# Scale rows by two small DMAs, inputs laid out by partition, fewer warming products

## The chip, the cores and the metric

The kernel runs on one core of one Trainium2 chip. Its engines work beside each other, each through its own list of instructions, and wait for one another on semaphores: TensorE (PE) does the matrix products, VectorE (DVE) and ScalarE (ACT) the elementwise work, GpSimd (POOL) small columns, SyncE (SP) issues the DMAs. The metric is device time in microseconds of one execution. Times count from the start of the profiled span unless said otherwise.

## The reference

`x` is 2048 x 256, `adj` 2048 x 2048, all float32. A layer norm with a relu, six graph layers with the same adjacency matrix, a residual; then a second layer norm, one graph layer with a degree-normed adjacency, and another residual:

```python
h = maximum(layernorm(x), 0)
z = h
for W in (W1, W2, W3, W4, W5, W6):     # 256>128>128>64>128>128>256
    z = relu(adj @ (z @ W))
x = x + z
h = maximum(layernorm(x), 0)
adj_hat = adj + eye(2048)
d = adj_hat.sum(axis=1) ** -0.5
x = x + relu((d[:, None] * adj_hat * d[None, :]) @ h @ W7)
```

Both `adj` and its transpose are handed to the kernel.

## The kernel before

Nodes stand in 16 chunks of 128, and in four groups ("banks") of 512 columns. Activations are kept with the features on the partitions, so `adj @ z` is a product of a chunk of z (128x128) with a 128x512 piece of the transposed matrix, summed over 16 chunks into one of the four banks of `acc`.

**The load stage.** SP loads chunk after chunk of the transpose (1 MB each) into a ring of four slots (`load_columns`, L237). For each chunk c:

- ScalarE takes absolute values as bf16 and sums them along the row (`column_sums`, L352, 1.9 us), and later writes the high half of the scaled chunk as float16 (`high_halves`, L359).
- GpSimd turns the row sum of a chunk into a power of two `ainv` and its reciprocal `ascale` with five tiny operations (`column_scale`, L300 to L304); VectorE does so for the last two chunks (L567 to L570).
- VectorE writes the low half (`low_halves`, L584, 2.35 us).
- TensorE does layer 1 in f32 straight on the ring (`columns`, L934), beside the layer norm's transposes (L914), the first small products `first_z` (L928) and row sums of the absolute values (L957).

SP loads chunk c only when TensorE is through with chunk c-4 and its low half is written (L254, L255), since they share a slot. The last two chunks are treated bank by bank (`last_columns`), so that VectorE can scale bank 0 (`evacuate`, L615) and TensorE can start layer 2's small products (`small_a`, L1026) while banks 2 and 3 are still being summed.

**The scales' row.** `evacuate` multiplies a bank by `tabrow`, the `ainv` of all 2048 columns, the same on every partition. But `ainv` is computed as a column, one value per partition. Before, each group of four chunks was spread by: VectorE writes four diagonal matrices (`diagonals`, L592, in the tile that later holds W7), TensorE multiplies them with ones (`tab_rows`, L967), ScalarE copies the bank out to `tabrow` (`tab_copy`, L365). The diagonals of group 0 stand ahead of low half 5, of group 1 ahead of low half 7, of group 2 ahead of low half 11; those of group 3 follow the column scale of the last chunk. W7's load waits for the last of these products (L257).

**The later stages.** Layers 2 to 6 and the last layer are products of the float16 halves, three for each piece (L986 to L988; two for the narrow layers, L1012 and L1015). TensorE's order is written out by hand.

**The start.** Before the first x has come, TensorE does products of ones with ones (`keep_warm`, L901): 8, then 2, then 3, between the first transposes and small products. The first chunk of the adjacency is loaded in two halves (L241 left, L242 right).

Of the kernel before, what the change touches and what calls it, by code (L numbers as in the profile page):

```python
# [23 lines left out]
P = 128  # L24
# [18 lines left out]
def adjacency_net(nc, x, adj, adj_t, w1, w2, w3, w4, w5, w6, w7, out):  # L43
    N, D = x.shape
    NC = N // P
    H = w1.shape[1]
    Q = w3.shape[1]
# [6 lines left out]
    x_v = x.rearrange("(c p) f -> p c f", p=P)  # L54
    out_v = out.rearrange("(c p) f -> p c f", p=P)

    with ExitStack() as ctx:
# [17 lines left out]
        eyeb = sb("eyeb", [P, P], BF16)  # L75
# [59 lines left out]
        diag = w7s[:, :, :].bitcast(BF16)  # L135
# [55 lines left out]
        diag_ready = sem("diag_ready")  # L191
        tab_mm = sem("tab_mm")
        tab_ready = sem("tab_ready")
# [32 lines left out]
        W_LOADS = 5  # L226
        TAB_BANK = (0, 1, 0, 1)
# [3 lines left out]
        def _(sp):  # L231
            def load_x(p):
                a, b = (0, pieces[1][1]) if p == 0 else pieces[p + 1]
                sp.dma_start(xs[:, a:b, :], x_v[:, a:b, :]).then_inc(x_in[p], 16)
# [5 lines left out]
            sp.dma_start(W1, w1.rearrange("(h p) n -> p h n", p=P)).then_inc(w_first, 16)  # L240
# [6 lines left out]
            for dst, src in ((W2, w2), (W3, w3), (W5, w5), (W4[0:Q, :], w4), (W4[Q:P, :], w4)):  # L247
                sp.dma_start(dst, src).then_inc(w_in, 16)
# [88 lines left out]
        def _(act):  # L337
# [33 lines left out]
            for c in range(NC - 1):  # L371
# [6 lines left out]
                if c == 1:  # L378
                    act.wait_ge(w_in, 16 * W_LOADS)
                    nc.scalar.activation(absw, wts[:, 2 * P:5 * P + Q], ACT.Abs).then_inc(absw_done, 1)  # L380
                if c == 8:
                    tab_copy(0)
                    tab_copy(1)
                if c == NC - 3:
                    tab_copy(2)
            high_halves(NC - 1)
            tab_copy(3)
# [112 lines left out]
        def _(dve):  # L500
# [25 lines left out]
            nc.vector.tensor_copy(eyeb[:, :], eye[:, :]).then_inc(eyes, 1)  # L526
# [168 lines left out]
            for c in range(NC - 2):  # L695
                if c == 5:
                    diagonals(0)
                    hT_taken(4)
                if c == 7:
                    diagonals(1)  # L700
                if c == 9:
                    hT_taken(5)
                if c == 11:
                    diagonals(2)
# [10 lines left out]
            dve.wait_ge(tab_ready, 1)  # L715
            evacuate(1, 0, True)
            column_scale(NC - 1)
            diagonals(3)
            own_maxima()
            dve.wait_ge(tab_ready, 2)  # L720
# [3 lines left out]
            dve.wait_ge(tab_ready, 3)  # L724
# [3 lines left out]
            dve.wait_ge(tab_ready, 4)  # L728
# [168 lines left out]
        def _(pe):  # L897
# [5 lines left out]
            def transposes(p):  # L903
# [5 lines left out]
                if p == 5:  # L909
                    pe.wait_ge(tab_ready, 2)  # L910
# [49 lines left out]

            def tab_rows(g):

                pe.wait_ge(diag_ready, g + 1)
                pe.wait_ge(hT_done, 5 if g < 2 else 6)
                if g == 3:
# [259 lines left out]
```

## Time and profile before

| | |
|---|---|
| median of 3 runs | 380.19 us (380.18 to 381.0) |
| the profiled execution: its own time | 379.74 us |
| its span, first to last instruction | 377.9 us |
| TensorE busy | 370.0 us (98%) |
| VectorE, ScalarE busy | 152.1 and 150.2 us (40% each) |
| GpSimd busy | 44.9 us (12%) |
| read from and written to DRAM | 36.41 and 2.10 MB |
| mean granted TensorE clock | 0.999 |

Span and own time differ by 1.8 us, which lie around the instructions. Shares are averages over stages with different limits: the load stage lasts to 83.8 us, the layers behind it the rest. An f32 product runs in two parts, so one of them is two instructions in the trace. The end of a matmul is modelled, and a few matmul records are missing; where starts follow closely, the distance of the starts is the better measure.

### The profile page before, as it was taken

What the parts mean: (1) busy time and instruction counts of PE and PEld (TensorE: products, weight loads), DVE (VectorE), ACT (ScalarE), POOL (GpSimd) and SP (SyncE); (2) the same over time, 40 slices, a digit from 0 to 9 for tenths busy, and PEclk for the clock granted to TensorE, in tenths of its full rate; (3) what the DMA queues carried; (4) which work ended last, traced back from release to release, by engine and by line L of the source; (5) the groups of instructions that cost most, each with busy time, mean ns of one, the idle gap of its engine ahead of it and who ended that gap; (6) DMA issues with size and microseconds to landing.
All of it is one profiled execution on the core that took longest, in us unless ns stands there. A gap on an engine that the chain in (4) does not pass through costs nothing.

```text
span 377.9 us, 5004 instructions
## 1 busy us (share of the span) xinstructions
PE 370.0 (98%) x1858; PEld 188.4 (50%) x1860; DVE 152.1 (40%) x335; ACT 150.2 (40%) x185; POOL 44.9 (12%) x100
## 2 busy tenths in 40 slices
PE   7999999999999999999999999999999999999995
PEld 6554545365555445444454444544555555555552
DVE  2688998698111132321151541055653311311112
ACT  2899899960443253433320000123134420411401
POOL 2435755200000000000003001011101000000000
PEclk9999999999999999999999999999999999999999
DMA  7996676415345565334000000000000010010101
GB/s 227 385 322 232 232 254 232 173 29 222 110 150 186 222 232 215 114 125 188 18 2 0 0 0 2 0 0 2 1 0 0 3 55 2 0 55 2 55 2 56
DMA packets 10323, 38.77 MB, mean 103 GB/s; under 512 B 960, under 2 KB 6080, under 8 KB 6336
## 3 DMA queue, kind: packets, MB, share of 16 engines
q1 hardware_dynamic: 10304, 38.51, 28.4%
q8 instruction: 13, 0.21, 0.2%
q14 instruction: 6, 0.05, 0.0%
HBM read 36.41 MB, written 2.10 MB: 102 GB/s over the span
## 4 chain that ended last, share of the span: by engine, by line
PE 77%; ACT 8%; DVE 4%; DMA 4%; issue 4%; POOL 3%; SPq 1%; DVEq 0%; ACTq 0%
PE acc L986 18%; PE acc L988 18%; PE acc L987 18%; PE acc L1012 6%; DMA ring<-in_adj_t 4%; PE acc L1015 3%; ACT at_hi L359 3%; PE acc L1026 3%; ACT at_lo L352 3%; PE acc L934 1%; DVE at_lo L584 1%; PE acc L1063 1%; PE work L1046 1%; PE work L1159 1%; POOL colz L300 1%
## 5 line engine op out<-in xcount | busy, mean ns | idle before, releaser
L986 PE MATMUL acc<-at_lo,z_hi 128*128 128x512 f16 (+1 forms) x256 | 97.0, 379 | 0.0
L987 PE MATMUL acc<-at_hi,z_lo 128*128 128x512 f16 (+1 forms) x256 | 97.0, 379 | 0.0
L988 PE MATMUL acc<-at_hi,z_hi 128*128 128x512 f16 (+1 forms) x256 | 97.0, 379 | 0.0
L584 DVE SCALAR_TENSOR_TENSOR at_lo<-ring,ascale,at_hi 128x2048 f16<-128x2048 f32 x16 | 37.5, 2347 | 7.2 <-ACT at_hi L359 7.0
L988 PEld LDWEIGHTS acc<-at_hi,z_hi 128*128 128x128 f16 x256 | 25.0, 98 | 30.2
L986 PEld LDWEIGHTS acc<-at_lo,z_hi 128*128 128x128 f16 x256 | 25.2, 98 | 28.1 <-issue 0.7
L987 PEld LDWEIGHTS acc<-at_hi,z_lo 128*128 128x128 f16 x256 | 25.0, 98 | 27.9 <-issue 0.3
L359 ACT ACTIVATE at_hi<-ring,ascale 128x2048 f16<-128x2048 f32 x16 | 31.8, 1992 | 2.2 <-POOL ascale L304 2.2
L1012 PE MATMUL acc<-at_hi,z_hi 128*128 128x512 f16 x128 | 30.8, 380 | 0.0
L409 ACT ACTIVATE ring<-ring 128x2048 f32<-128x2048 f32 x16 | 30.4, 1901 | 0.2 <-DMA ring<-in_adj 0.2
L934 PE MATMUL acc<-ring,z_lo 128*128 128x512 f32 x64 | 29.4, 597 | 0.8 <-DMA ring<-in_adj_t 0.6
L934 PE MATMUL acc<-ring,z_hi 128*128 128x512 f32 x64 | 29.1, 599 | 0.2 <-DMA ring<-in_adj_t 0.2
L352 ACT ACTIVATE at_lo<-ring 128x2048 bf16<-128x2048 f32 x14 | 26.6, 1902 | 4.3 <-DMA ring<-in_adj_t 4.2
L402 ACT ACTIVATE z_hi<-acc,mm 128x512 f16<-128x512 f32 (+1 forms) x12 | 7.4, 616 | 43.3 <-PE acc L1026 36.1
L615 DVE SCALAR_TENSOR_TENSOR zT<-acc,tabrow 128x512 f32<-128x512 f32 (+1 forms) x12 | 8.3, 689 | 40.5 <-PE acc L988 40.0
L986 PE MATMUL acc<-at_lo,ring 128*128 128x512 f16 x64 | 24.3, 379 | 0.0
L987 PE MATMUL acc<-at_hi,ring 128*128 128x512 f16 x64 | 24.3, 379 | 0.0
L988 PE MATMUL acc<-at_hi,ring 128*128 128x512 f16 x64 | 24.3, 379 | 0.0
L1012 PEld LDWEIGHTS acc<-at_hi,z_hi 128*128 128x128 f16 x128 | 12.0, 100 | 15.6 <-issue 4.6
L934 PEld LDWEIGHTS acc<-ring,z_lo 128*128 128x128 f32 x64 | 11.6, 190 | 13.4 <-issue 11.3
L934 PEld LDWEIGHTS acc<-ring,z_hi 128*128 128x128 f32 x64 | 11.5, 190 | 13.1 <-issue 11.9
L402 ACT ACTIVATE z_hi<-work,mm 128x512 f32 x4 | 2.8, 688 | 35.4 <-PE work L1051 35.4
(192 smaller groups left out, 404.0 us busy)
## 6 DMA issues: line engine op xcount, KB each, us to landing
ring<-in_adj SPq DMA_DIRECT2D x16, 1024.0 KB, 4.8
ring<-in_adj_t SPq DMA_DIRECT2D x15, 1024.0 KB, 4.8
xs<-in_x SPq DMA_DIRECT2D x3, 512.0 KB, 10.7
out<-xs SPq DMA_DIRECT2D x3, 512.0 KB, 2.9
ring<-in_adj_t SPq DMA_DIRECT2D x2, 512.0 KB, 6.6
xs<-in_x SPq DMA_DIRECT2D x2, 256.0 KB, 5.2
w7s<-in_L_gnn_W SPq DMA_DIRECT2D x1, 256.0 KB, 3.1
out<-xs SPq DMA_DIRECT2D x1, 256.0 KB, 2.1
```

The costliest lines, as they stand in the source:

```text
L352: nc.scalar.activation(abs_of(c), ring[:, c % CG, :], ACT.Abs, accum_out=rowsum[:, c:c + 1]).then_inc(abs_done, 1)
L359: nc.scalar.activation(at_hi[:, c, :], ring[:, c % CG, :], ACT.Copy, scale=ascale[:, c:c + 1]).then_inc(a_hi, 1)
L402: nc.scalar.activation(z_hi[:, l % 2, bass.ds(it * CG, CG), 0:width], z_bank(l, it, width), ACT.Copy, scale=mm[:, l + 1:l + 2]).then_inc(z ...
L409: nc.scalar.activation(again[b % 2], again[b % 2], ACT.Copy, accum_out=degree[:, b:b + 1]).then_inc(deg_row, 1)
L584: nc.vector.scalar_tensor_tensor(out=at_lo[:, c, :], in0=ring[:, c % CG, :], scalar=ascale[:, c:c + 1], in1=at_hi[:, c, :], op0=ALU.mult, ...
L934: return nc.tensor.matmul(acc[:, it * IT:(it + 1) * IT], z1_of(c), ring[:, c % CG, it * IT:(it + 1) * IT], start=c == 0, stop=c == NC - 1)
L986: nc.tensor.matmul(out_, zh, b, start=first, stop=False)
L987: nc.tensor.matmul(out_, zl, a, start=False, stop=False)
L988: return nc.tensor.matmul(out_, zh, a, start=False, stop=last)
L1012: nc.tensor.matmul(out_, z_hi[:, (l - 1) % 2, j, :], at_hi[:, j, i], start=j == 0, stop=False)
L1015: done = nc.tensor.matmul(out_[half, :], z_hi[:, (l - 1) % 2, j, 0:Q], at_lo[:, j, i], start=False, stop=j >= NC - 2)
L1026: last = nc.tensor.matmul(acc[:, bass.ds(it * IT + c * width, width)], zT[:, c * P:(c + 1) * P], w, start=True, stop=True)
```

## The change

- `diagonals`, `tab_rows` and `tab_copy` are gone, with their waits. VectorE casts four columns of `ainv` to bf16 (`tab_scales`) at the same places. SP writes them to a DRAM tensor `ainv_rows` with a DMA that turns 128x4 into four rows (`tab_rows_out`, elements of 2 bytes), waits until it has landed, and loads 512 values back onto all 128 partitions (`tab_rows_in`). The out-DMAs of groups 0, 1, 2 stand behind the loads of chunks 8, 10, 14, the in-DMAs behind those of 9, 11, 15; group 3 follows behind all of them. `evacuate` now waits for the in-DMA.
- x is handed over as 128 x 16 x 256, so that a partition's rows lie together: runs of 2 or 4 KB in place of 1 KB. The small weights are one array of 128 rows: W1 one run of 1 KB for each partition in place of two of 512 bytes, the others in one DMA in place of five. W7 likewise.
- Warming products: 6, 1 and 2 in place of 8, 2 and 3.
- A cast of the identity to bf16 at the start and TensorE's wait for `tab_ready` before the last transposes are gone.

```diff
-        eyeb = sb("eyeb", [P, P], BF16)
+        ainvb = sb("ainvb", [P, NC], BF16)
+        rows = nc.dram_tensor("ainv_rows", (NC, P), BF16, kind="Internal").ap()
...
-            sp.dma_start(W1, w1.rearrange("(h p) n -> p h n", p=P)).then_inc(w_first, 16)
+            sp.dma_start(wts[:, 0:2 * P], weights[:, 0:2 * P]).then_inc(w_first, 16)
...
-            for dst, src in ((W2, w2), (W3, w3), (W5, w5), (W4[0:Q, :], w4), (W4[Q:P, :], w4)):
-                sp.dma_start(dst, src).then_inc(w_in, 16)
+            sp.dma_start(wts[:, 2 * P:5 * P + Q], weights[:, 2 * P:5 * P + Q]).then_inc(w_in, 16)
...
+            def tab_rows_out(g):
+
+                c = slice(g * CG, (g + 1) * CG)
+                sp.wait_ge(tab_cast, g + 1)
+                sp.dma_start(rows[c, :].rearrange("c p -> p c"), ainvb[:, c],
+                             allow_slow_non_contiguous=True).then_inc(tab_out, 16)
+
+            def tab_rows_in(g):
+
+                sp.wait_ge(tab_out, 16 * (g + 1))
+                sp.dma_start(tabrow[:, g * IT:(g + 1) * IT],
+                             rows[g * CG:(g + 1) * CG, :].rearrange("c p -> (c p)").unsqueeze(0).to_broadcast(
+                                 [P, IT])).then_inc(tab_in[g], 16)
+
             for c in range(CG, NC):
                 sp.wait_ge(l1_mm, c - CG + 1)
                 sp.wait_ge(a_lo, c - CG + 1)
                 load_columns(c)
-            sp.wait_ge(tab_mm, G)
-            sp.dma_start(w7s[:, :, :], w7.rearrange("(h p) n -> p h n", p=P)).then_inc(w_late, 16)
+                if c in (8, 10, 14):
+                    tab_rows_out({8: 0, 10: 1, 14: 2}[c])
+                if c in (9, 11, 15):
+                    tab_rows_in({9: 0, 11: 1, 15: 2}[c])
+            tab_rows_out(3)
+            tab_rows_in(3)
+            sp.dma_start(w7s[:, :, :], w7).then_inc(w_late, 16)
...
-            def tab_copy(g):
-
-                act.wait_ge(tab_mm, g + 1)
-                nc.scalar.activation(tabrow[:, g * IT:(g + 1) * IT], work[:, TAB_BANK[g], :],
-                                     ACT.Copy).then_inc(tab_ready, 1)
...
-            def diagonals(g):
+            def tab_scales(g):
 
                 dve.wait_ge(a_scale, (g + 1) * CG)
-                if g >= 2:
-                    dve.wait_ge(tab_mm, g - 1)
-                nc.vector.tensor_tensor(diag[:, g % 2, :].rearrange("p (c n) -> p c n", c=CG),
-                                        eyeb[:, :].unsqueeze(1).to_broadcast([P, CG, P]),
-                                        ainv[:, g * CG:(g + 1) * CG].unsqueeze(2).to_broadcast([P, CG, P]),
-                                        ALU.mult).then_inc(diag_ready, 1)
+                nc.vector.tensor_copy(ainvb[:, g * CG:(g + 1) * CG], ainv[:, g * CG:(g + 1) * CG]).then_inc(tab_cast, 1)
...
-            dve.wait_ge(tab_ready, 4)
+            dve.wait_ge(tab_in[3], 16)
             evacuate(1, 3, True)
...
-            keep_warm(8, 0)
+            keep_warm(6, 0)
             transposes(0)
-            keep_warm(2, 2)
+            keep_warm(1, 2)
             first_z(0)
             transposes(1)
-            keep_warm(3, 2)
+            keep_warm(2, 2)
```

SP's list of DMAs from the loads of chunks 4 onward to W7's, before (`ring` is a slot for a chunk):

```order
L237 DMA ring<-in_adj_t 128x2048 x12
L258 DMA w7s<-in_L_gnn_W 128x2x256
L264 DMA ring<-in_adj 128x2048 x16
```

and now:

```order
L234 DMA ring<-in_adj_t 128x2048 x5
L253 DMA ainv_rows<-ainvb 128x4x1
L234 DMA ring<-in_adj_t 128x2048
L259 DMA tabrow<-ainv_rows 128x512
L234 DMA ring<-in_adj_t 128x2048
L253 DMA ainv_rows<-ainvb 128x4x1
L234 DMA ring<-in_adj_t 128x2048
L259 DMA tabrow<-ainv_rows 128x512
L234 DMA ring<-in_adj_t 128x2048 x3
L253 DMA ainv_rows<-ainvb 128x4x1
L234 DMA ring<-in_adj_t 128x2048
L259 DMA tabrow<-ainv_rows 128x512
```

The third out-DMA stands between the loads of chunk 14 and of chunk 15; the fourth pair follows behind these rows.

VectorE's list before, from the scaling of z of the last piece to the scaling of bank 0 (`w7s` holds the diagonals, `at_lo` the low halves 10 to 13):

```order
L558 TENSOR_SCALAR z_lo<-work,rstd 128x128 x4
L584 SCALAR_TENSOR_TENSOR at_lo<-ring,ascale,at_hi 128x2048
L592 TENSOR_TENSOR w7s<-eyeb,ainv 128x512
L584 SCALAR_TENSOR_TENSOR at_lo<-ring,ascale,at_hi 128x2048 x2
L567 TENSOR_SCALAR colz<-rowsum 128x1
L568 TENSOR_SCALAR ainv<-colz 128x1
L570 RECIPROCAL ascale<-ainv 128x1
L584 SCALAR_TENSOR_TENSOR at_lo<-ring,ascale,at_hi 128x2048
L615 SCALAR_TENSOR_TENSOR zT<-acc,tabrow 128x512
```

and now:

```order
L560 TENSOR_SCALAR z_lo<-work,rstd 128x128 x4
L586 SCALAR_TENSOR_TENSOR at_lo<-ring,ascale,at_hi 128x2048
L592 CAST ainvb<-ainv 128x4
L586 SCALAR_TENSOR_TENSOR at_lo<-ring,ascale,at_hi 128x2048 x2
L569 TENSOR_SCALAR colz<-rowsum 128x1
L570 TENSOR_SCALAR ainv<-colz 128x1
L572 RECIPROCAL ascale<-ainv 128x1
L586 SCALAR_TENSOR_TENSOR at_lo<-ring,ascale,at_hi 128x2048
L612 SCALAR_TENSOR_TENSOR zT<-acc,tabrow 128x512
```

The order is kept; the 128x512 product with the identity has become a cast of 128x4, between the low halves of chunks 10 and 11.

## Rows read from the trace of the kernel before

**Rows 1.** The page: the chain that ended last, shares by engine.

```profile
PE 77%; ACT 8%; DVE 4%; DMA 4%; issue 4%; POOL 3%; SPq 1%; DVEq 0%; ACTq 0%
```

**Rows 2.** Busy time by stage: length, five engines, clock, DMA share, GB/s.

```profile
7.80:12.90 5.10, 4.77 (x18) 2.27 (x17) 2.02 (x8) 2.02 (x3) 1.04 (x4) 1.00 1.04 403
12.90:64.40 51.50, 51.34 (x219) 26.88 (x222) 43.60 (x75) 49.71 (x42) 27.10 (x63) 1.00 0.76 268
64.40:83.80 19.40, 18.51 (x73) 8.93 (x74) 15.23 (x24) 14.82 (x14) 4.20 (x10) 1.00 0.35 122
83.80:377.90 294.10, 289.57 (x1518) 144.75 (x1516) 88.41 (x217) 81.61 (x125) 10.43 (x13) 1.00 0.18 65
```

**Rows 3.** Timeline, TensorE, end of load stage: start, length, instruction, idle before.

```profile
71.13 3.70 PE L934 MATMUL acc<-ring,z_lo 128*128 128x512 f32 x8 [0.63 <-DMA ring<-in_adj_t]
75.68 1.16 PE L1026 MATMUL acc<-wts,zT 128*128 128x128 f32 x8 [0.21 <-DVE zT L615]
...
78.40 0.38 PE L967 MATMUL work<-w7s,onesb 128*128 128x512 bf16 x1
78.61 1.88 PE L934 MATMUL acc<-ring,z_lo 128*128 128x512 f32 x4
...
83.83 0.38 PE L986 MATMUL acc<-at_lo,z_hi 128*128 128x512 f16 x1
```

**Rows 4.** Timeline, TensorE, from the start to chunk 1.

```profile
1.96 3.70 PE L901 MATMUL work<-ones 128*128 128x128 f32 x16 [1.96 <-POOL mirror L280]
...
5.72 0.61 PE L901 MATMUL work<-ones 128*128 128x128 f32 x4
...
7.79 3.68 PE L934 MATMUL acc<-ring,z_hi 128*128 128x512 f32 x8
...
12.09 0.66 PE L914 MATMUL work<-eye,z_hi 128*128 128x128 f32 x4 [0.17 <-DVE z_hi L548]
12.90 3.70 PE L934 MATMUL acc<-ring,z_hi 128*128 128x512 f32 x8 [0.16 <-DMA ring<-in_adj_t]
```

**Rows 5.** Line L241, load of chunk 0's left half: issue and landing.

```profile
L241 SPq DMA_DIRECT2D ring<-in_adj_t x1: 459/459/459, 1.7 to 1.7; - x1
...
DMA to landing us min/median/max: 5.9/5.9/5.9
```

**Rows 6.** Line L237 from 66 to 67.5 us, load of chunk 15.

```profile
L237 SPq DMA_DIRECT2D ring<-in_adj_t x1: 328/328/328, 66.3 to 66.3; - x1
...
DMA to landing us min/median/max: 4.8/4.8/4.8
```

**Rows 7.** Timeline, VectorE, from 59 to 85 us.

```profile
59.98 1.12 DVE L558 TENSOR_SCALAR z_lo<-work,rstd 128x128 f32<-128x128 f32 x4 [1.74 <-PE work L928]
...
63.29 0.68 DVE L592 TENSOR_TENSOR w7s<-eyeb,ainv 128x512 bf16<-128x512 bf16 x1
...
74.94 0.68 DVE L615 SCALAR_TENSOR_TENSOR zT<-acc,tabrow 128x512 f32<-128x512 f32 x1
...
76.11 0.69 DVE L592 TENSOR_TENSOR w7s<-eyeb,ainv 128x512 bf16<-128x512 bf16 x1
...
84.09 0.69 DVE L615 SCALAR_TENSOR_TENSOR zT<-acc,tabrow 128x512 f32<-128x512 f32 x1 [0.44 <-PE acc L1026]
```

**Rows 8.** Timeline, ScalarE, from 51 to 67 us.

```profile
51.02 1.06 ACT L365 ACTIVATE tabrow<-work 128x512 bf16<-128x512 f32 x2
...
66.86 2.00 ACT L359 ACTIVATE at_hi<-ring,ascale 128x2048 f16<-128x2048 f32 x1 [1.53 <-POOL ascale L304]
```

**Rows 9.** Timeline, GpSimd, at 64 us.

```profile
64.13 2.16 POOL L302 TENSOR_TENSOR colz<-colk,colz 128x1 f32<-128x1 f32 x1
```

**Rows 10.** Busy time of two stretches; the last two columns are DMA.

```profile
14.00:16.00 2.00, 2.00 (x6) 0.81 (x5) 1.71 (x8) 2.00 (x4) 0.81 (x4) 1.00 1.06 361
60.00:64.00 4.00, 4.00 (x24) 1.48 (x22) 4.00 (x7) 4.00 (x4) 2.31 (x2) 1.00 0.55 227
```

**Rows 11.** DMA issues: operation, count, size, median us from issue to landing.

```profile
out<-xs SPq DMA_DIRECT2D x2, 128.0 KB, 2.0
```

More of the change, by code:

```diff
@@ L40, with adjacency_net @@
 ONE_BIT = 2.0 ** 23 + 1.0
[L43 to L47, printed above, removed]
+def adjacency_net(nc, x, adj, adj_t, weights, w6, w7, out):
+    N = adj.shape[0]
+    NC, D = x.shape[1:]
+    H = P
+    Q = weights.shape[1] - 5 * P
     IT = 512
@@ L190, in adjacency_net @@
         redm_done = sem("redm_done")
-        diag_ready = sem("diag_ready")
-        tab_mm = sem("tab_mm")
-        tab_ready = sem("tab_ready")
+        tab_cast = sem("tab_cast")
+        tab_out = sem("tab_out")
+        tab_in = [sem(f"tab_in{g}") for g in range(G)]
         z_mm = sem("z_mm")
@@ L233, in load_x @@
                 a, b = (0, pieces[1][1]) if p == 0 else pieces[p + 1]
-                sp.dma_start(xs[:, a:b, :], x_v[:, a:b, :]).then_inc(x_in[p], 16)
+                sp.dma_start(xs[:, a:b, :], x[:, a:b, :]).then_inc(x_in[p], 16)
             def load_columns(c):
@@ L696, in _ @@
                 if c == 5:
-                    diagonals(0)
+                    tab_scales(0)
                     hT_taken(4)
                 if c == 7:
-                    diagonals(1)
+                    tab_scales(1)
                 if c == 9:
@@ L703, in _ @@
                 if c == 11:
-                    diagonals(2)
+                    tab_scales(2)
                 if c == 2:
@@ L714, in _ @@
                     column_scale(NC - 2)
-            dve.wait_ge(tab_ready, 1)
+            dve.wait_ge(tab_in[0], 16)
             evacuate(1, 0, True)
             column_scale(NC - 1)
-            diagonals(3)
+            tab_scales(3)
             own_maxima()
-            dve.wait_ge(tab_ready, 2)
+            dve.wait_ge(tab_in[1], 16)
             evacuate(1, 1, True)
@@ L723, in _ @@
             low_halves(NC - 2)
-            dve.wait_ge(tab_ready, 3)
+            dve.wait_ge(tab_in[2], 16)
             evacuate(1, 2, True)
@@ L959, in row_sums @@
                 last.then_inc(r_mm, 1)
[L961 to L965, printed above, removed]
-                    pe.wait_ge(tab_ready, 2)
-                nc.tensor.matmul(work[:, TAB_BANK[g], :], onesb[:, :], diag[:, g % 2, :], start=True,
-                                 stop=True).then_inc(tab_mm, 1)
             def weight_norm_products():
@@ L1216, with across @@
     nc = _bacc.Bacc("TRN2", target_bir_lowering=False, num_devices=1)
-    arrays, args = {}, []
-    for name in _INS:
-        a = _np.ascontiguousarray(inputs["adj"].T if name == "adj_t" else inputs[name])
-        arrays[f"in_{name}"] = a
-        args.append(nc.dram_tensor(f"in_{name}", a.shape, _mybir.dt.from_np(a.dtype), kind="ExternalInput").ap())
-    out = nc.dram_tensor("out", arrays["in_x"].shape, _mybir.dt.float32, kind="ExternalOutput").ap()
+    a = {name: _np.asarray(value) for name, value in inputs.items()}
+    rows, half = a["x"].shape[0] // P, a["L0_gnn_W1"].shape[0] // P
+    def across(w, parts):
+        return w.reshape(parts, P, -1).transpose(1, 0, 2)
+    w4 = a["L0_gnn_W4"]
+    laid_out = {
+        "x": across(a["x"], rows),
+        "adj": a["adj"],
+        "adj_t": a["adj"].T,
+        "weights": _np.concatenate([across(a["L0_gnn_W1"], half).reshape(P, -1), a["L0_gnn_W2"], a["L0_gnn_W3"],
+                                    a["L0_gnn_W5"], _np.concatenate([w4, w4], axis=0)], axis=1),
+        "w6": a["L0_gnn_W6"],
+        "w7": across(a["L1_gnn_W"], half),
+    }
+    arrays, args = {}, []
+    for name, value in laid_out.items():
+        arrays[f"in_{name}"] = _np.ascontiguousarray(value)
+        args.append(nc.dram_tensor(f"in_{name}", value.shape, _mybir.dt.from_np(value.dtype),
+                                   kind="ExternalInput").ap())
+    out = nc.dram_tensor("out", a["x"].shape, _mybir.dt.float32, kind="ExternalOutput").ap()
     adjacency_net(nc, *args, out)
```

20 lines of the change are left out of this document (1 added, 19 removed).

## The prediction

> **What bounds the kernel now.** I read the page's chain first: TensorE holds 77% of it [rows 1]. It is an average, so next come the busy times by stage [rows 2]. From 83.8 us to the end TensorE is busy 289.57 of 294.10 us; the change touches nothing there, so this stage keeps its length. From 12.9 to 64.4 us, while the adjacency matrix comes in, TensorE is busy 51.34 of 51.50 us: it sets the pace, though ScalarE is nearly as full (49.71). Between 64.4 and 83.8 us it stands still for 0.9 us. So the change can move only the moment at which the stage of layers 2 and later starts, 83.83 us [rows 3], and everything behind it moves with it.
>
> Then the places where TensorE waits. At the start: its first f32 product on adjacency data stands at 7.79 us [rows 4], just behind the landing of the left half of chunk 0, issued at 1.7 and landed 5.9 later, at 7.6 [rows 5]; ahead of that, only warming and small products. It waits 0.17 before 12.09 and 0.16 before 12.90 (DMA, chunk 1) [rows 4]; the ends of matmuls are modelled late, so the true gaps are larger. At the end: 0.63 before 71.13 for the load of chunk 15, and 0.21 before 75.68 for the scaling of bank 0 by VectorE [rows 3]. The load of chunk 15 is issued at 66.3 and lands in 4.8 [rows 6]; it waits for the low half of chunk 11, which stands in VectorE's queue behind the scaling of z at 59.98, another low half and the diagonals at 63.29 [rows 7]. The scaling at 74.94 [rows 7] hangs on a longer chain: ScalarE's high half of chunk 12 at 66.86 waited 1.53 us for GpSimd's column scale [rows 8], one of whose tiny operations took 2.16 us at 64.13 [rows 9], until a low half on VectorE was over.
>
> **The start.** Four of thirteen warming products go. The first eight (16 instructions) take 3.70 us [rows 4], so two fewer end about 0.9 earlier; all of them stand before 7.79 us, and what follows waits for the left half at 7.6 in either kernel. Worth by itself: 0. Its cover is the load; its risk is the clock (rivals). The loads themselves: the 16 DMA engines are fully busy from 7.8 to 12.9 (share 1.04) [rows 2], so cost per packet counts. In a stretch with only 8 KB packets a busy share of 0.55 moves 227 GB/s, which is 413 at full share; in one with many 1 KB packets 1.06 moves 361, or 341 [rows 10]. For 1 KB on one engine that is 16 x 1024/413 = 40 ns against 48: at least 8 ns for every packet saved. Ahead of chunk 1's landing the two first loads of x and that of W1 lose 128 packets each: 384 x 8 / 16 = 0.2 us. Bounds: 0 (the stretch before 7.8 is limited by latency, not packets) and -0.7 (both gaps at 12.09 and 12.90 gone, at twice the idle time shown). I take -0.2. The five weight loads made into one, and the later x, land where TensorE has no wait: 0, hidden behind 51 us of products.
>
> **TensorE loses four products.** Each spread of scales is a bf16 128x512 product; 78.40 to 78.61 is one, 0.22 us [rows 3]. Three stand before 71.13, so TensorE would come there 0.65 earlier; but it waits there for chunk 15, so this counts only as far as that load is earlier. The fourth stands behind: -0.2 on the path.
>
> **Chunk 15's load.** Its releaser moves by two terms. The scaling of z follows TensorE's products for piece 5 [rows 7], ahead of which two spreads are gone: -0.4. The diagonals, 0.68 us at 63.29 [rows 7], become a cast of 128x4, an element on each partition for every 128 before: between 0 and 0.68; I charge 0.15, since its size is nearly nothing and only a start-up is left: -0.5. Issue of the load: 0.9 earlier, and 0.2 more from the start. Against it: between the loads of 14 and 15 the new scattering DMA now goes through the same queue. It moves 512 elements of 2 bytes each, 32 on each engine. No row shows such packets. From below: 8 ns each (the packet overhead above), 0.3 us; from above: as much as a whole 1 KB packet, 48 ns, 1.5 us. I take 0.4, nearer the overhead, as two bytes carry nothing else. Its issue stands directly behind load 14 and its cast is made before low half 11, so SP does not wait for it. Chunk 15 then lands about 0.7 earlier, at 70.4.
>
> The Trainium skill speaks against this: DMA: Bandwidth & Descriptors, Rules for kernel authors, says that a strided last dimension becomes one descriptor per element, and its Specifications that transfers under 512 B cost a read-modify-write. No run here shows it; if it doubled the upper bound, the sum would lose its gain.
>
> **The chain to bank 0.** ScalarE loses two copies, 1.06 us at 51.02 [rows 8], and comes earlier to everything behind; GpSimd's five operations for chunk 12 still have to find gaps between VectorE's low halves 10 and 11, and the 0.68 between them, where the diagonals stood, is now almost closed, but low half 11 ends 0.9 earlier. GpSimd is released by that end, after which some of its short operations remain: I take 0.6 of the 0.9, bounds 0 and -1.5 (the whole ScalarE wait). High half 12, sums 14, high half 13, low half 13, scaling of bank 0 follow back to back: 75.68 becomes 75.1. With the start's 0.2 it is 74.9. From chunk 15 the products before it take 75.68 - 0.21 - 71.13 = 4.3 us or less, so 70.4 gives 74.7: bank 0 is late last, by 0.2 us, and the load close behind.
>
> **Sum.** -0.2 (start) -0.6 (bank 0) -0.2 (fourth spread) = -1.0 us. The profiled execution has a span of 377.9 and its own time 379.74, hence 378.7; the median of the runs shown is 380.19, 0.45 above that execution, so on its scale 379.2.
>
> What the new way adds beside this is a chain for the last four scales: cast, a DMA to DRAM, SP's wait, a DMA back. Nothing stands behind SP's waits except loads that come ready later; behind the last one stands w7's load, which nothing reads in this stage. VectorE reads the last quarter of the row at 84.09 and the scales are ready at 76.11 now [rows 7], about 75.5 then. A 128 KB DMA on an idle queue lands in 2.0, a 1 MB load in 4.8 [rows 6, 11]. At 2.0 to 2.8 each, with two issues of 0.5, it is there by 80 to 81.5: hidden, with 1.5 us or more to spare.
>
> **Rivals.**
> 1. The gain is swallowed: GpSimd's operations, now without the gap of the diagonals, come out at 66.6 as before, and the wait at 75.68 stays. Left: 0.2 to 0.4 us, 379.9. For it: the 2.16 us operation [rows 9] shows how one missed gap costs a whole low half. Against: the low halves themselves come earlier.
> 2. The scattering DMA is dear. With x us for its packets chunk 15 lands at 70.0 + x; it replaces bank 0 as the last wait from x = 0.6, has eaten the gain at 1.6, and makes the kernel slower by over 0.3% from 2.7 (0.09 us for each 2 byte packet on an engine). At 1.5, the upper bound above: 380.1; at 3.5: 382.1. For it: nothing in the trace is so small. Against: the overhead that larger packets show is 8 ns.
> 3. The clock rises late: slower. 16 warming instructions in 3.70 us (0.22 apart) are at the lower of the two levels, 1.2 GHz; 4 in 0.61 from 5.72 on at 2.4 GHz [rows 4]: the rise came after 3.5 us of unbroken work. With two products fewer, which end 0.9 earlier, TensorE may stand still for some tenths before its first transposes, and with four fewer, once the clock is up, for up to 0.8 us before the left half lands. If the rise then slips past the products on chunk 0, these take up to twice their 3.4 us. The existing gaps before chunk 1 take up under 1: +1.5 to +3 on the start, 380.8 to 382.2. It decides as soon as the rise comes later than about 9 us, when over a third of chunk 0 has run slowly and the gaps are used up. Against: six of the eight products ahead of the rise stay, and other small products come forward into the freed time. The Trainium skill (TensorE: Matmul & The Clock Gate, What's actually happening) has the gate follow how busy the array has lately been; by that rule these gaps are what counts, and the trace, with its single rise after unbroken work, agrees as far as it goes.
> 4. The last quarter of the row comes after 83.3: each DMA would have to take over 3.5 us on a queue that is idle. Price: the excess, 1 us or so, 380.2.
>
> **Chances.** Forecast 62%, with its own range 378.3 to 379.8 (start 0 to -0.7, bank 0 -0.3 to -1.0). Rival 1 15%, rival 2 10%, rival 3 9%, rival 4 4%. About 0.3%, 1.14 us, is what a measurement of this kernel can tell from no change: 379.05 and 381.33. The forecast's middle lies just inside; a good half of its weight, somewhat over 0.4 in all with larger gains of the GpSimd chain, lies below. Rivals 1 and 4, most of 2 and part of 3 lie inside. Slower: the dear end of 2, most of 3 and a little of 4, 12%. The range for 8 in 10 is 378.2 to 380.9.
>
> **What the new profile would show.** TensorE's product on chunk 0 at about 7.6, chunk 1 at 12.7; no bf16 128x512 product in the load stage; chunk 15's products at about 70.4; bank 0's first small product at 75.1; the first product of layer 2 at 82.8; from there to the end 294.1 us. The four small DMAs to DRAM in 2 to 3 us when alone. The forecast is wrong if the first products of 512 columns are 0.87 us apart (clock), if the load behind a scattering DMA takes over 6 us (dear packets), or if VectorE waits for a DMA before its last scaling.

## The result, and the profile after

The changed kernel takes 430.7 us (426.51 to 432.8, 6 runs) beside 380.24 us (379.89 to 381.0, 6 runs) of the kernel before on the same chip: ratio 1.1304, 95% interval 1.1244 to 1.1365. It is slower by 50.5 us; the prediction had it 1 us faster, with 380.9 as the upper end. The profiled execution took 427.33 us with a span of 425.3.

Three parts of the page of the kernel after: TensorE's totals, the chain that ended last by engine, and the two groups of small DMAs (operation, count, KB, median us from issue to landing).

```profile
PE 379.8 (89%) x1848; PEld 190.9 (45%) x1848; DVE 150.4 (35%) x334; ACT 148.3 (35%) x181; POOL 36.8 (9%) x100
...
PE 67%; DMA 21%; DVE 4%; ACT 4%; issue 2%; SPq 1%; DVEq 0%; POOL 0%; ACTq 0%
...
tabrow<-ainv_rows SPq DMA_DIRECT2D x4, 128.0 KB, 5.0
...
ainv_rows<-ainvb SPq DMA_DIRECT2D x4, 1.0 KB, 18.5
```

In the chain DMA goes from 4% [rows 1] to 21%. The last row points at the cause: four DMAs of 1 KB land 18.5 us after their issue in the median (13.8 to 20.4).

What waits for it, by the view of waits of the kernel after (engine, line, releaser: us in total, times, longest):

```profile
PE acc L929 <- DMA ring<-in_adj_t: 32.9, 4, 14.3
```

Before, TensorE's only such waits in this part were 0.63 and the small ones at the start [rows 3, 4]. Here are the four in TensorE's timeline, the first product of layer 2, and the wait before the last bank's small products (start, length, instruction, idle time before it):

```profile
58.55 5.89 PE L929 MATMUL acc<-ring,z_lo 128*128 128x512 f32 x8 [9.30 <-DMA ring<-in_adj_t]
...
76.94 5.23 PE L929 MATMUL acc<-ring,z_lo 128*128 128x512 f32 x8 [6.41 <-DMA ring<-in_adj_t]
...
85.96 5.37 PE L929 MATMUL acc<-ring,z_lo 128*128 128x512 f32 x8 [2.81 <-DMA ring<-in_adj_t]
...
108.12 6.70 PE L929 MATMUL acc<-ring,z_lo 128*128 128x512 f32 x8 [14.33 <-DMA ring<-in_adj_t]
...
123.23 0.38 PE L972 MATMUL acc<-at_lo,z_hi 128*128 128x512 f16 x1
...
130.19 2.07 PE L1012 MATMUL acc<-wts,zT 128*128 128x128 f32 x8 [5.50 <-DVE zT L612]
```

SP's own timeline says how (its columns are the same; the lengths are those of the issue):

```profile
37.40 0.43 SPq L253 DMA_DIRECT2D ainv_rows<-ainvb  x1
40.48 0.34 SPq L234 DMA_DIRECT2D ring<-in_adj_t  x1
54.54 0.33 SPq L259 DMA_DIRECT2D tabrow<-ainv_rows  x1
54.96 0.38 SPq L234 DMA_DIRECT2D ring<-in_adj_t  x1
55.40 0.42 SPq L253 DMA_DIRECT2D ainv_rows<-ainvb  x1
55.91 1.01 SPq L234 DMA_DIRECT2D ring<-in_adj_t  x1
75.26 0.33 SPq L259 DMA_DIRECT2D tabrow<-ainv_rows  x1
75.68 7.92 SPq L234 DMA_DIRECT2D ring<-in_adj_t  x3
83.65 0.43 SPq L253 DMA_DIRECT2D ainv_rows<-ainvb  x1
89.73 0.33 SPq L234 DMA_DIRECT2D ring<-in_adj_t  x1
```

The out-DMAs ahead of loads do two things. The load issued behind one does not land before it: chunk 9's load, issued at 40.48, lands 18.0 us later, at 58.5, and TensorE starts at 58.55; chunk 11's takes 21.0 and chunk 15's 18.3, against 4.8 for the same load before [rows 6]. And the load behind SP's wait isn't issued at all: chunk 10's goes out at 54.96 and those of chunks 12 to 14 at 75.68 and after, each time when the in-DMA has gone.

The last chain stands alone in the queue, so it shows the price itself (chain of waits of the kernel after, from 90 to 132 us: start, length, what):

```profile
111.68 13.80 DMA ainv_rows<-ainvb
...
125.50 3.92 DMA tabrow<-ainv_rows
...
129.44 0.70 DVE zT L612
...
130.19 1.86 PE acc L1012 x7
```

Busy times of six stretches of the kernel after; the columns are those of [rows 2]:

```profile
49.00:58.50 9.50, 0.25 (x1) 0.00 (x0) 2.08 (x11) 0.00 (x0) 0.00 (x0) 0.70 0.76 72
58.50:70.40 11.90, 11.85 (x40) 6.53 (x40) 5.84 (x3) 7.79 (x6) 3.06 (x11) 0.81 1.13 144
93.50:108.10 14.60, 0.29 (x1) 0.00 (x0) 2.68 (x4) 1.34 (x1) 0.00 (x0) 0.62 0.74 72
112.00:114.00 2.00, 2.00 (x3) 0.71 (x3) 0.00 (x0) 1.89 (x1) 0.00 (x0) 0.50 0.13 1
114.00:125.00 11.00, 10.69 (x52) 5.66 (x50) 6.76 (x12) 2.06 (x3) 0.37 (x1) 0.99 0.01 1
130.20:425.30 295.10, 290.52 (x1510) 145.25 (x1510) 87.69 (x216) 80.88 (x124) 10.42 (x13) 0.99 0.18 65
```

Look at the last two columns. Of the DMA issued at 111.68 the engines are busy with a share of 0.13 for 2 us and with 0.01 for the 11 us that follow: its packets are gone at once, and what takes the time is the landing. Where 8 KB packets of a load are behind such a DMA (49 to 58.5, 93.5 to 108.1) the engines count as busy at 0.76 and 0.74, yet move 72 GB/s, where 0.55 moved 227 before [rows 10]: they seem to hold packets that don't get on. And the granted clock falls to 0.5 (1.2 GHz, the lower of its two levels) in the 2 us at 112, when TensorE has come out of its wait of 14.33 us, and is 0.81 on average behind the wait of 9.30.

The account closes on two numbers. The span grows by 425.3 - 377.9 = 47.4 us. TensorE was busy 370.0 us before and is 379.8 after: 9.8 more, although the four spreads and four warming products are gone, so it is the lower clock (the 64 instructions `ring,z_lo`, two for each product, have a mean of 745 ns after, 38.0 us busy in all; before it was 597 ns and 29.4). Its idle time grows from 7.9 to 45.5, 37.6 more: 32.9 + 5.5 in the five waits, less what it waited before. Not all of it lies ahead of layer 2, whose first product stands at 123.23, 39.4 later than the 83.83 of [rows 3]. The other 8.0 us come behind it: the wait of 5.50 before the last bank's small products, and the lower clock behind that wait. Those small products stood here before (TensorE's timeline):

```profile
85.12 1.05 PE L1026 MATMUL acc<-wts,zT 128*128 128x128 f32 x8
```

From there to the end it was 377.9 - 85.12 = 292.8 us, and it is 295.1 from 130.20 after; the clock granted from 130.19 to 134.6 is 0.50.

### The profile page after: what moved, and what is told of

It is laid out like the page before. It is cut to its first block, busy times and chain, and to the rows that moved or that the text cites. A ratio compares the mean times of both kernels' runs of the same rounds, so it can differ in the third digit from the quotient of the medians.

```text
span 425.3 us, 4975 instructions
## 1 busy us (share of the span) xinstructions
PE 379.8 (89%) x1848; PEld 190.9 (45%) x1848; DVE 150.4 (35%) x334; ACT 148.3 (35%) x181; POOL 36.8 (9%) x100
## 4 chain that ended last, share of the span: by engine, by line
PE 67%; DMA 21%; DVE 4%; ACT 4%; issue 2%; SPq 1%; DVEq 0%; POOL 0%; ACTq 0%
PE acc L972 16%; PE acc L973 16%; PE acc L974 16%; DMA ainv_rows<-ainvb 12%; DMA ring<-in_adj_t 8%; PE acc L998 5%; PE acc L1001 3%; PE acc L1012 2%; ACT at_hi L374 2%; DVE at_lo L586 2%; ACT at_lo L367 1%; PE acc L1049 1%; PE work L1032 1%; DMA tabrow<-ainv_rows 1%; PE work L1141 1%
## 5 line engine op out<-in xcount | busy, mean ns | idle before, releaser
L929 PE MATMUL acc<-ring,z_lo 128*128 128x512 f32 x64 | 38.0, 745 | 32.9 <-DMA ring<-in_adj_t 32.9
L586 DVE SCALAR_TENSOR_TENSOR at_lo<-ring,ascale,at_hi 128x2048 f16<-128x2048 f32 x16 | 37.6, 2349 | 30.9 <-ACT at_hi L374 30.8
L929 PEld LDWEIGHTS acc<-ring,z_lo 128*128 128x128 f32 x64 | 14.6, 241 | 52.1 <-DMA ring<-in_adj_t 31.9
L446 ACT ACTIVATE ring<-xs,nbias,rstd 128x256 f32<-128x256 f32 x16 | 8.3, 588 | 20.4 <-DVE nbias L842 20.4
```

The source lines that it names most:

```text
L446: return nc.scalar.activation(dst, xs[:, k:k + 1, :], ACT.Relu, scale=r[:, k:k + 1], bias=n[:, k:k + 1])
L586: nc.vector.scalar_tensor_tensor(out=at_lo[:, c, :], in0=ring[:, c % CG, :], scalar=ascale[:, c:c + 1], in1=at_hi[:, c, :], op0=ALU.mult, ...
L929: return nc.tensor.matmul(acc[:, it * IT:(it + 1) * IT], z1_of(c), ring[:, c % CG, it * IT:(it + 1) * IT], start=c == 0, stop=c == NC - 1)
```

## Experiments

Every run below that is a version of this kernel was timed beside the kernel before on the same chip.

**1. `m_shapes`: the DMA's price by itself.** Theory: what costs is 2 byte writes that lie next to each other in DRAM. Rivals: the number of elements; the byte count of one; the ordering of SP's queue.

```diff
+landed(sp.dma_start(packed2.rearrange("c p -> p c"), s2, ...))                  # as in the changed kernel
+landed(sp.dma_start(near2[:, :, 0:1].rearrange("c p k -> p c k"), s2, ...))     # 64 B apart
+landed(sp.dma_start(packed4.rearrange("c p -> p c"), s4, ...))                  # 4 B each
+landed(sp.dma_start(one2.rearrange("c p -> p c"), s2[:, 0:1], ...))             # 128 only
+landed(sp.dma_start(runs8, s2))                                                 # 8 B runs, packed
+landed(sp.dma_start(far8[:, 0:4], s2))                                          # 8 B runs, 512 B apart
+landed(sp.dma_start(spots[...], s2, ...))                                       # to on-chip memory
+sp.dma_start(packed2 ..., s2); landed(sp.dma_start(load, adj[...]))             # 1 MB load behind
+act.dma_start(load, adj[...])                     # 1 MB load on ScalarE's queue, beside a packed one
```

> A kernel with nothing but DMAs, one after the other, each waited for and each twice (the graph network is left out, the output is zeros). In the changed kernel the 512 packets of 2 bytes leave the engines within about a microsecond, yet the DMA lands 13.8 us after its issue. Theory C (count): every short write to DRAM takes a turn of its own in the memory, 12 us / 512 = 23 ns, wherever it goes. Then 512 writes of 2 bytes land in about 14 us packed, 64 bytes apart and 512 bytes apart; 512 writes of 4 bytes as well; 128 writes of 2 or of 8 bytes in 2 + 3 = 5 us. Theory A (address): only writes that fall into the same short stretch of DRAM wait for each other. Then packed 2 byte ones take 14, those 512 bytes apart about 2.5, 128 of 8 bytes packed somewhere between 3 and 6, and 8 bytes 512 apart 2.2. Theory E (engine): the packet itself is slow wherever it ends; then 512 writes of 2 bytes into on-chip memory take 14 too, where A and C have about 2.5. 128 writes of 512 bytes: about 2.2 by all. The load of 1 MB behind a packed scatter: 13 to 19 us by all that let the queue stand still, 5 if only the semaphore is late; the same load from ScalarE's queue beside the scatter tells whether a second queue escapes (5 us) or not (about 15).

DMA issues of this run (operation, count, KB, median us to landing):

```profile
load<-in_adj ACTq DMA_DIRECT2D x1, 1024.0 KB, 16.2
...
packed<-s SPq DMA_DIRECT2D x4, 1.0 KB, 14.3
far<-s SPq DMA_DIRECT2D x4, 1.0 KB, 1.6
...
near<-s SPq DMA_DIRECT2D x2, 1.0 KB, 1.9
packed<-s SPq DMA_DIRECT2D x2, 2.0 KB, 9.0
one<-s SPq DMA_DIRECT2D x2, 0.2 KB, 16.1
spots<-s SPq DMA_DIRECT2D x2, 1.0 KB, 2.1
```

The same 512 elements of 2 bytes take 14.3 us packed and 1.9 us with 64 bytes between them, so neither the count nor the size of an element is the price. A quarter of the elements, packed in 256 bytes, is no cheaper (16.1). 128 runs of 8 bytes took 3.4 packed and 1.4 with 512 bytes between them (`far` in the rows mixes these with 2 byte elements at 1.8). To on-chip memory the elements take 2.1, 512 bytes apart on each partition; `m_steps` below has them 4 bytes apart there, and the time is the same. A 1 MB load alone took 4.9; right behind a packed DMA on SP's queue 17.9; and from ScalarE's queue, issued at the same moment as a packed one on SP's, 16.2: the hold-up isn't the order of one queue. The Trainium skill (DMA: Bandwidth & Descriptors, Issuing engines are not separate DMA queues) says that DMAs of all issuing engines run on the same 16 DMA engines; with 16.2 this run agrees.

**2. `m_steps`: how near is near.**

```diff
+landed(sp.dma_start(apart(k), s2[:, :].unsqueeze(2), ...))     # k: 4, 8, 16, 32, 64 B apart
+landed(sp.dma_start(runs16, wide[:, 0:8]))                     # 128 runs of 16 B, packed
+landed(sp.dma_start(spots[:, 0:8:2]..., s2[:, :]..., ...))      # to on-chip memory, 4 B apart
+sp.dma_start(apart(32), ...); landed(sp.dma_start(load, adj[...]))   # 1 MB load behind
```

> DMAs alone again (the graph network is left out, the output is zeros), each waited for and twice. The first such run fits a landing of about 1.5 us plus 0.4 us for every write that falls into the same 64 bytes of DRAM: 32 writes in each 14 to 16 us, 16 writes 9.0, 8 writes (runs of 8 bytes) 3.4, one write 1.9. Theory L (line): 512 writes of 2 bytes, placed 4, 8, 16, 32, 64 bytes apart, have 16, 8, 4, 2, 1 writes in 64 bytes and land in 8.5, 5, 3.3, 2.5, 1.9 us; 128 runs of 16, 32 and 64 bytes in 3.0, 2.3 and 1.5 us. Rival R (region): what counts is how many bytes the whole scatter spans; then 4 bytes apart (2 KB) 9, 8 bytes apart 6, and the curve need not halve; a span of 16 KB at 32 apart would already be 1.9. 512 writes of 2 bytes 4 apart into on-chip memory: 2.1 by both. A 1 MB load behind the scatter 64 bytes apart: at most 6.5 us, where it was 17.9 behind the packed one.

DMA issues of this run:

```profile
load<-in_adj SPq DMA_DIRECT2D x1, 1024.0 KB, 5.7
apart64b<-s SPq DMA_DIRECT2D x3, 1.0 KB, 2.1
apart4b<-s SPq DMA_DIRECT2D x2, 1.0 KB, 9.7
apart8b<-s SPq DMA_DIRECT2D x2, 1.0 KB, 3.2
apart16b<-s SPq DMA_DIRECT2D x2, 1.0 KB, 2.3
apart32b<-s SPq DMA_DIRECT2D x2, 1.0 KB, 1.9
runs<-wide SPq DMA_DIRECT2D x2, 2.0 KB, 1.4
...
spots<-s SPq DMA_DIRECT2D x2, 1.0 KB, 2.1
```

Put the two runs together by the number of separate writes that fall into 64 bytes: 32 writes 13.7 to 17.3 us; 16 writes 8.3 to 9.9 (2 byte elements 4 apart, and 4 byte elements packed); 8 writes 2.8 to 3.9 (2 byte elements 8 apart, and runs of 8 bytes); 4 writes 1.4 to 2.5; 2 or 1 write 1.4 to 2.1. Different counts (512, 128), sizes (2, 4, 8 bytes) and extents (256 bytes to 4 KB) go together by this count. From 16 to 8 the price falls by more than half, which was not expected, and 4 writes cost less than expected (16 byte runs 1.4 for 3.0). At a distance of 4 bytes the scatter takes 9.7 to DRAM and 2.1 to on-chip memory. A 1 MB load right behind the scatter 64 bytes apart takes 5.7, where it took 17.9 behind the packed one. That it is 64 bytes, and not 32 or 128, is only the measure chosen here; the runs don't settle it.

**3. `k_spread`: the packed spread alone**, on the kernel before (inputs, loads and warming untouched). Edit: the change's `tab_rows_out`, `tab_rows_in` and `tab_scales` in place of `diagonals`, `tab_rows` and `tab_copy`.

> The kernel before with the new spread of the scales alone (the packed 2 byte scatter); inputs and 8, 2, 3 warming products as before. The inputs and the warming moved nothing that could be measured, so all of the loss should be here: 427 to 433. If part of the loss comes from a meeting with the new inputs: clearly below 427.

The profiled execution takes 431.62 us (span 429.8, mean granted clock 0.943), and a second one 439.24 (0.937); before is 380.31. TensorE waits 36.2 us in 5 places for loads, and VectorE 8.0 once for `tabrow`. The spread by itself has the whole loss, as far as two executions show it.

**4. `k_inputs_warm`, `k_inputs`, `k_warm`: the change without the spread**, and its two halves.

```diff
-sp.dma_start(xs[:, a:b, :], x_v[:, a:b, :])            +sp.dma_start(xs[:, a:b, :], x[:, a:b, :])
-for dst, src in ((W2, w2), ...): sp.dma_start(...)     +sp.dma_start(wts[:, 2 * P:5 * P + Q], weights[...])
-keep_warm(8, 0) ... (2, 2) ... (3, 2)                  +keep_warm(6, 0) ... (1, 2) ... (2, 2)
```

> The kernel before with everything of the change except the spread: inputs laid out by partition and 6, 1, 2 warming products; diagonals, products and copies as before. In the changed kernel the first product on chunk 0 stands at 7.15 (before 7.79) and chunk 1's at 12.23 (12.90), and up to 45.55 (46.22) TensorE is 0.67 us early. Theory S: the start keeps its gain to the end: 380.24 - 0.65 = 379.6. Rival: the early gain is lost at the load of chunk 15 or in the chain to bank 0: 380.2.

> The kernel before with the inputs laid out by partition alone; warming 8, 2, 3 as before. If the loads set the start, as the prediction had it, this has the whole 0.65 us: 379.6, first product on chunk 0 at 7.15. If the warming products stood in the way, first product at 7.6 to 7.8 and 380.0 to 380.2.

> The kernel before with 6, 1, 2 warming products alone. If the loads set the start: first product on chunk 0 at 7.7, 380.2. If the warming products did: up to 0.5 us earlier, 379.7. If the clock rises later with fewer of them, up to 382.

Both edits: 380.0 us, ratio 0.9992 (0.9982 to 1.0003). Inputs alone: 380.36, 1.0005 (0.9995 to 1.0014). Warming alone: 379.92, 1.0001 (0.999 to 1.0012), with a mean granted clock of 0.998. None can be told from no change, and the 379.6 expected of the first two isn't borne out. The first product on chunk 0 stood at 8.13, 8.75 and 7.92 us in these profiles, at 7.15 in the changed kernel's and at 7.79 before [rows 4]. That scatter is larger than the 0.2 us that I had given to the packets, so a single profile can't show it. TensorE's timeline in `k_warm` shows what stands ahead of that product:

```profile
5.83 1.22 PE L928 MATMUL work<-wts,at_hi 128*128 128x128 f32 x4
...
7.27 0.81 PE L901 MATMUL work<-ones 128*128 128x128 f32 x4
7.92 1.02 PE L934 MATMUL acc<-ring,z_hi 128*128 128x512 f32 x2
```

It comes straight behind the warming products, without a wait, though the left half, issued at 1.7, had landed 5.2 later, at 6.9. And four small products take 1.22 us where the same four took 0.71 before. That can't be put down to the missing warming products: the four take 1.06 in `k_inputs`, which has all of them, and 0.71 in the changed kernel, which lacks them too.

**5. `k_near`: the change with every element in 64 bytes of its own.** The kernel leaves out the scales' values: the in-DMAs read back a 1 KB row of constants (`flat_ones`), written once at the start, so it doesn't compute the network.

```diff
-rows = nc.dram_tensor("ainv_rows", (NC, P), BF16, kind="Internal").ap()
+rows = nc.dram_tensor("ainv_rows", (NC, P, 32), BF16, kind="Internal").ap()
...
-sp.dma_start(rows[c, :].rearrange("c p -> p c"), ainvb[:, c], ...)
+sp.dma_start(rows[c, :, 0:1].rearrange("c p k -> p c k"), ainvb[:, c].unsqueeze(2), ...)
...
-             rows[g * CG:(g + 1) * CG, :].rearrange("c p -> (c p)")...      # what the in-DMA reads
+             ones_row.rearrange("c p -> (c p)")...
```

> The changed kernel with the same number of 2 byte writes, each in 64 bytes of its own, so that only their address differs; the DMA back reads a KB of constants instead of the scales (the scales' values are left out, sizes and waits are the same). If the piled-up writes are the whole of the loss, out-DMAs land in 2 us, and the kernel runs at what the prediction had for a cheap scatter: 379.2, between 378.5 and 380. Rival: the detour through DRAM costs by itself, by the waits of SP or the last chain: above 381.

380.08 us (12 runs) beside 380.31: ratio 0.9993 (0.9975 to 1.0011), just above the expected 378.5 to 380. The out-DMAs land in 2.1 us alone and in up to 5.7 beside a load. This layout takes the whole 50 us away, with the queue, the waits and the places of these DMAs as they are in the change. That the in-DMA reads constants isn't what does it: `k_last_packed` and `k_first_packed` below read the same constants and are slow. TensorE's timeline in `k_near`, end of the load stage:

```profile
68.11 5.77 PE L937 MATMUL acc<-ring,z_lo 128*128 128x512 f32 x12 [0.51 <-DMA ring<-in_adj_t]
...
75.02 1.16 PE L1020 MATMUL acc<-wts,zT 128*128 128x128 f32 x8 [0.60 <-DVE zT L619]
...
82.95 0.38 PE L980 MATMUL acc<-at_lo,z_hi 128*128 128x512 f16 x1
```

Beside [rows 3]: bank 0's product at 75.02 (was 75.68), the first of layer 2 at 82.95 (was 83.83).

**6. `k_runs8` and `k_runs16`: complete kernels with longer runs.** The first writes each partition's four scales as one run of 8 bytes and lets VectorE read the row permuted; the second writes f32 (runs of 16 bytes) and lets ScalarE permute and cast.

```diff
+rows = nc.dram_tensor("ainv_rows", (G, P, CG), BF16, kind="Internal").ap()      # runs16: F32
...
+sp.dma_start(rows[g, :, :], ainvb[:, c]).then_inc(tab_out, 16)                  # runs16: ainv[:, c]
...
+t = t.rearrange("p (n c) -> p c n", c=CG)                                       # runs8
+nc.scalar.activation(tabrow[...], w7s[...].rearrange("p (n c) -> p c n", c=CG), ACT.Copy)   # runs16
```

> The changed kernel with the scales written to DRAM as they stand, one run of 8 bytes for each partition (128 writes), read back as 1 KB, and the order of the columns set right where VectorE reads the row. Complete and with the same result. Theory L: 8 writes in 64 bytes, the out-DMA lands in 3.4 us on an idle queue; the load of chunk 15 is pushed by about 2 us: 379.5 to 381.5. If the count of writes mattered, a quarter of 512: 50 / 4 = 12 us lost, 392.

> A complete version with the same result: the scales go to DRAM as float32 columns, one run of 16 bytes for each partition (128 writes, 4 in 64 bytes; alone such a DMA lands in 1.4 us), come back as 2 KB on each partition into W7's tile, and ScalarE copies them in the right order to the bf16 row, as it did before. TensorE's four products and VectorE's diagonals are gone, ScalarE's copies stay. Theory L: the out-DMAs cost no more than those 64 bytes apart, 379.5 to 380.3, by 0.2 to 0.8 us faster than before. Rival, that any short write hurts beside the 1 MB loads, as the 8 byte runs did (7.2 us to landing in the kernel against 3.4 alone): 382 to 387.

`k_runs8`: 387.21 us, ratio 1.0161 (1.0131 to 1.0192); the forecast of 379.5 to 381.5 missed. Its out-DMAs land in 2.9 to 9.7 us, and TensorE waits 3.41 and 3.13 us for loads. So 8 writes in 64 bytes are still too dear in this place. `k_runs16`: 381.14 us, ratio 1.0028 (1.0008 to 1.0047); the forecast of 379.5 to 380.3 missed. The out-DMAs are cheap now (1.4 alone, up to 6.0 beside a load). Its profiled execution took 382.85, more than its median, and loses its time at chunk 15's load: issued at 66.77, landed 6.2 later, with TensorE waiting 2.31 and its eight instructions behind that wait taking 5.40 in place of 3.70 (TensorE's and ScalarE's timelines in `k_runs16`):

```profile
72.96 5.40 PE L929 MATMUL acc<-ring,z_lo 128*128 128x512 f32 x8 [2.31 <-DMA ring<-in_adj_t]
...
83.04 1.15 ACT L381 ACTIVATE tabrow<-w7s 128x512 bf16<-128x512 f32 x1 [2.29 <-DMA w7s<-ainv_rows]
```

The last copy waits 2.29 for its DMA and takes twice as long as the one it replaces, but TensorE has no wait behind it. Why that load was late here isn't settled. TensorE's first product of layer 2 stands at 86.77 there. Neither beats the kernel before.

**7. `k_last_packed` and `k_first_packed`: which of the four DMAs costs what.** As `k_near`, but with the last one, or the first three, packed.

```diff
+if g < G - 1:        # k_first_packed: if g == G - 1
+    (64 B apart, as k_near)
+else:
+    sp.dma_start(packed[c, :].rearrange("c p -> p c"), ainvb[:, c], ...)
```

> The kernel with the writes 64 bytes apart, except that the out-DMA of the last four scales is the packed one (constants are read back, the scales' values are left out). Splits the loss: this has only the chain cast, out, in, scaling of bank 3. The cast is made at 75.5, out lands 13.8 later, in 3 to 4 later, the scaling then starts at 93 in place of 84: with some slow clock behind the wait 380.1 + 9 to 12 = 389 to 392. If the loss were all in blocked loads: 380.1.

> The complement: the out-DMAs of the first three groups packed, the last one 64 bytes apart. Only the loads of chunks 9 to 12 and 15 stand behind them. In the changed kernel TensorE waited 9.3, 6.4, 2.8 and 14.3 us for loads, 32.9 in all, and ran part of the time at the lower clock: 415 to 422. If the two parts overlapped, they would not add up to the whole 50 us.

Last one packed: 392.33 us (389 to 392 expected), ratio 1.0322 (1.0302 to 1.0341), 12.2 more than `k_near` (which was timed on another chip; before was 380.36 on this one and 380.31 on that). First three packed: 423.41 (415 to 422 expected), ratio 1.1143 (1.1118 to 1.1169), 43.3 more. In the first, VectorE's timeline has nearly the whole price in one wait (TensorE waits 10.35 of it):

```profile
94.77 0.69 DVE L624 SCALAR_TENSOR_TENSOR zT<-acc,tabrow 128x512 f32<-128x512 f32 x1 [11.41 <-DMA tabrow<-flat_ones]
```

In the second TensorE waits for loads (view of waits):

```profile
PE acc L942 <- DMA ring<-in_adj_t: 37.8, 4, 14.8
```

These are two ways to be late: one without a load behind it, one through the loads. The two add up to 55.5, 5 more than all four packed. In the changed kernel both kinds of wait of TensorE are shorter than here, 32.9 for loads against 37.8 and 5.50 for the last scaling against 10.35; why is not resolved.

## Why the prediction was wrong

**The step that failed** is the scattering DMA's term in "Chunk 15's load": bounds 0.3 and 1.5 us, value 0.4. The DMA takes 13.8 us alone in the changed kernel and 14.3 in `m_shapes`. Both bounds were packet time on the engines, taken from the overhead of 8 ns and from a 1 KB packet; this DMA's packets are indeed gone within 2 us (share 0.13, then 0.01), but the landing comes some 12 us later. What the trace of before had nothing on was not the packet but the landing of such writes in DRAM, and a bound worked out from another resource doesn't bound it. I had written that no row shows such packets, and still let neither end reach the 10 us range.

**Rival 2 had most of the mechanism**: a dear scatter that holds the load behind it, though it looked for the price in the packets. Its prices stopped at 3.5 us and its chance was 10%. Carried on, its formula for chunk 15 alone (70.0 + x) gives +12 us for x = 13.8. It also named one of four places: the same DMA stands ahead of chunks 9, 11 and 15, and in the last chain. I had costed only the one nearest to the tightest wait, as if the others had slack without end. They have a few us: in the changed kernel chunk 9's load was issued 8.8 us before TensorE came to a stand for it (40.48 to 49.25), where a load took 4.8 before. Two of the prediction's own signs of being wrong came: a load behind the scatter over 6 us (18.0 to 21.0), and VectorE waiting for a DMA before its last scaling (6.56).

**Rival 4 (the last quarter late)** came true as well, at 11.4 us of waiting in `k_last_packed` where it was priced at 1. The prediction had the out-DMA and the in-DMA at 2.0 to 2.8 us each. The second took 3.9 in the changed kernel, 3.3 in `k_last_packed` and 2.9 by itself in `m_shapes`; the first is the failed term again.

**The place.** The prediction let the change move only the start of layer 2. That start moved by 39.4 us, and 8.0 more were lost behind it, by the last quarter of the row and the clock.

**SP's waits**: "Nothing stands behind SP's waits except loads that come ready later" failed. With out-DMAs of 2.1 to 5.7 us it holds: `k_near` issues chunk 10's load at 45.01. In the changed kernel it went out at 54.96, right behind the wait, and the next three at 75.68.

**The clock (rival 3)** had no price for the reason given: `k_warm` has the time of the kernel before. The rise at the start can't be read from the granted clock, which is 1.00 from 1.9 us on before and after, but only from the distance of the starts: small products that start 0.2 us apart come to start 0.14 apart from about 5 us on in the changed kernel, and 0.11 apart only from about 8 in `k_inputs`, which has all warming products. In none of these profiles does it reach the products on chunk 0, whose first eight instructions take 3.60 to 3.68 us. The clock was low in and behind the long waits, which the prediction had not looked at: 9.8 us of the 47.4.

**What held**, as far as `k_near` shows it with the dear term taken out: no bf16 spread products in the stage, the stage of layer 2 from 82.95 (82.8 forecast), bank 0's product at 75.0 (74.9 with the start's 0.2, 75.1 without), with the last wait of 0.60 for VectorE and not for the load, and 294.3 us from there to the end. Chunk 15's load went out at 65.30, 1.0 earlier than before, and landed in 4.8, at 70.1 (70.4 forecast). TensorE still waited for it: its load of the weights for chunk 15's first product had waited 0.9 for it, and that product, inside the row at 68.11, starts at 70.18, 0.68 behind the one before, where the others are 0.43 apart. The 0.51 us at 68.11 is for the load ahead of it, which I had not looked at. The gain of 0.9 us in this one profile isn't told apart from nothing by 12 runs (0.9993, 0.9975 to 1.0011): forecast and no change both fit.

**The start.** That fewer warming products are worth nothing held, but not for the reason given. I had them hidden behind the left half of chunk 0; `k_warm` has its first product 1.0 us after that half landed, `k_inputs` 2.7 after (landed at 6.0, product at 8.75), both times right behind other products of TensorE. The landing at 7.6 and the product at 7.79 before were neighbours, not shown to be cause and effect. The packets' -0.2 can't be measured at all.

**The cited rules.** The prediction cited two rules of the Trainium skill (DMA: Bandwidth & Descriptors): one descriptor for each element of a strided last dimension, and a read-modify-write under 512 B. Neither by itself is what costs here: 512 such elements of 2 bytes land in 1.9 us when apart. In the same page of the Trainium skill, Rules for kernel authors also advises the hardware's DMA transpose and not a plain DMA whose access pattern is rearranged, a difference that it puts at 19 times. The change's out-DMA is such a plain DMA, a 128x4 tile written as four rows. No run here has the hardware's transpose beside it, and the rearranging alone isn't the price: with the same rearranged pattern the DMA took 14.3 us packed and 1.9 apart. Still, that warning should have been weighed as a rival with a price of its own. With the 2.0 us of [rows 11] that figure of the Trainium skill gives 38 us a DMA, an estimate on the far side of the measured 14, where my upper bound lay at 1.5.

## What to carry to other kernels

Before a kernel writes small elements to DRAM, count how many separate writes fall into the same 64 bytes: with up to 4 the DMA landed within 2.5 us here when alone, with 8 in about 3, with 16 in about 9 and with 32 in about 14, and a 1 MB load behind the packed one, on either of the two queues tried, took 11 to 13 us longer. In the kernel elements 64 bytes apart cost nothing that could be measured; runs of 8 and of 16 bytes made it 1.6% and 0.3% slower than before. No run here reads such spaced elements back, so a complete kernel that gains by this detour is not shown. And when a change puts an operation into the program that the trace has no row for, let the range reach to where a measurement by itself would be needed to exclude it, and ask of each place where it stands, not only the tightest, what waits behind it.

## What the runs showed of the hardware that was not expected

- 512 writes of 2 bytes into 1 KB of DRAM land in 13.7 to 17.3 us, 512 writes of 2 bytes 64 bytes apart in 1.9; 128 packed into 256 bytes take 16.1. During the wait the DMA engines show a share of 0.00 to 0.01 when nothing is behind.
- A 1 MB load behind it takes 17.9 us on the same queue and 16.2 from another engine's queue, against 4.9 alone; the engines then show a share of 0.75 at 72 GB/s. A busy share is no sign that bytes move.
- Behind waits of 9 to 14 us the granted clock was 0.81 over 12 us and 0.5 for 2 us, and TensorE's products on chunks 8 to 15 became 25% longer on average (745 against 597 ns).
- At the start the load of the left half of chunk 0 landed 4.2 to 5.9 us after its issue from profile to profile, the right half 6.0 to 8.2, and the first product on it moved by 1.6 us (7.15 to 8.75): changes of some tenths are hidden there.
